# Reordering matmuls, a softplus addition and exponentials inside the chunk loop of a two-layer selective scan

## The diff under test

It moves jobs within the lists and adds or drops none. On TensorE `x_proj(0)` goes from behind unit 2's `v_second` to between its two v parts, in the place of an `out_proj` part; `dt_proj` goes from unit 4 to unit 3; the `out_proj` parts go one or two places later; `n_sum(0)` goes from the end of unit 12 (behind `u_block(1)`) to between unit 12's two v parts. On VectorE `softplus_sum` goes from inside unit 4 (ahead of the boundary product `first`) to the jobs ahead of unit 5, and `residual` goes from unit 5 to unit 6. On ScalarE `exps(0, 0, 4)` goes ahead of `ut_copy(1)`.

```diff
--- before.py
+++ after.py
@@ -635,8 +635,8 @@
                      ("own", exps(3, 8, N)),
                      ("pre", conv_out(1)),
                      ("front", ut_copy(0)),
+                     ("front", exps(0, 0, 4)),
                      ("front", ut_copy(1)),
-                     ("front", exps(0, 0, 4)),
                      ("front", exps(0, 4, 8)),
                      ("front", ut_copy(2)),
                      ("own", seed(1)),
@@ -882,25 +882,26 @@
 
             amid = [(0, "own", z_part(0, 0)),
                     (1, "own", z_part(1, 0)),
-                    (2, "late", out_proj(0, 0)),
-                    (3, "late", out_proj(1, 0)),
+                    (2, "front", x_proj(0)),
+                    (3, "late", out_proj(0, 0)),
                     (4, "back", n_sum(2)),
                     (5, "pre", x_part(0, 0)),
                     (6, "pre", x_part(1, 0)),
                     (7, "pre", conv(0, 0)),
                     (8, "back", n_sum(3)),
                     (9, "pre", conv(2, 0)),
-                    (10, "pre", conv(3, 0))]
+                    (10, "pre", conv(3, 0)),
+                    (12, "own", n_sum(0))]
 
             items = [(0, "own", z_part(0, 1)),
                      (0, "back", n_sum(1)),
                      (1, "own", z_part(1, 1)),
-                     (2, "late", out_proj(0, 1)),
-                     (2, "front", x_proj(0)),
                      (2, "front", x_proj(1)),
                      (2, "pre", x_transpose),
-                     (3, "late", out_proj(1, 1)),
-                     (4, "front", dt_proj),
+                     (3, "late", out_proj(0, 1)),
+                     (3, "front", dt_proj),
+                     (4, "late", out_proj(1, 0)),
+                     (4, "late", out_proj(1, 1)),
                      (5, "pre", x_part(0, 1)),
                      (6, "pre", x_part(1, 1)),
                      (7, "pre", conv(0, 1)),
@@ -911,7 +912,6 @@
                      (10, "pre", conv(3, 1)),
                      (11, "front", u_block(0)),
                      (12, "front", u_block(1)),
-                     (12, "own", n_sum(0)),
                      (13, "front", u_block(2)),
                      (14, "front", u_block(3)),
                      (15, "front", mid_state)]
@@ -1024,8 +1024,6 @@
                     dve.tensor_tensor_scan(a[:, to], a[:, to], v[:, to], 0.0,
                                            ALU.mult, ALU.add).then_inc(s["scan_done"], 1)
                 h_end = da[et][:, b, :, BT - 1]
-                if u == 4 and there("front", c):
-                    softplus_sum(g + 1, c + 1)
                 if b < NB - 1:
                     dve.wait_ge(s["scan_done"], 2 * NU * g + 2 * u + 2)
                     dve.tensor_tensor(first[:, et, :], a0[et][:, b + 1, :], h_end, ALU.mult
@@ -1077,7 +1075,8 @@
             items = [(1, "back", gate(1)),
                      (3, "own", zero_carry),
                      (5, "back", gate(2)),
-                     (5, "late", residual),
+                     (5, "front", softplus_sum),
+                     (6, "late", residual),
                      (7, "front", correction),
                      (8, "front", step_size),
                      (9, "back", gate(3)),
```

## The computation

```python
xz = jnp.einsum('bld,ed->ble', rmsnorm(x), in_w); xb, z = split(xz)
xb = silu(causal_conv4(xb) + cb)
dbc = jnp.einsum('ble,re->blr', xb, xp_w)          # delta (16), B (16), C (16)
delta = softplus(einsum('blr,er->ble', dbc[..., :16], dtw) + dtb)
dA = exp(delta[..., None] * -exp(a_log))
mi = delta[..., None] * Bm[:, :, None, :] * xb[..., None]
# for each t:  v = 0.6 v + mi;  h = dA h + v;  y = sum_n h C
y = (y + dp * xb) * silu(z)
x = x + einsum('ble,de->bld', y, out_w)
```

## The kernel as it stood

| what | value |
|---|---|
| median of 3 executions | 2616.17 us (2605.25 to 2618.51) |
| profiled execution | 2605.25 us, its span 2603.2 us |
| busy TensorE / VectorE / ScalarE / GpSimd | 2199.8 / 1916.5 / 1777.7 / 1921.9 us |
| one chunk in the middle: VectorE's start of unit 1 to the same in the next chunk | 1306.44 to 1370.70, 64.3 us |
| mean granted clock of TensorE | 0.926 |

### Its profile

How to read it: one execution, slowest core, us unless ns; L and a number is a source line. 1 busy time by engine, 2 the same in 40 slices (tenths; PEclk the granted TensorE clock), 3 DMA queues, 4 the chain that set the end, 5 groups by cost and what they waited for, 6 DMA issues and landing times. The chain is left out here.

```text
span 2603.2 us, 35595 instructions
## 1 busy us (share of the span) xinstructions
PE 2199.8 (85%) x10344; PEld 1254.4 (48%) x10344; DVE 1916.5 (74%) x3026; ACT 1777.7 (68%) x3962; POOL 1921.9 (74%) x1039
## 2 busy tenths in 40 slices
PE   5989998988998988898899899988988856259993
PEld 3444544444444444454444455444544425236662
DVE  1788888887878888878888888888888864652222
ACT  6877877777878778878778788777887733112223
POOL 0688888888888888878888888888888870017773
PEclk8999999999999999999999999999999866569997
DMA  4488988888989889889888989888898886305556
GB/s 142 79 149 156 165 161 156 158 155 152 167 151 167 164 166 166 164 147 178 160 162 160 166 151 168 162 159 155 157 164 162 156 135 207 108 23 103 102 101 157
DMA packets 294127, 388.04 MB, mean 149 GB/s; under 512 B 16800, under 2 KB 206496, under 8 KB 293984
## 3 DMA queue, kind: packets, MB, share of 16 engines
q0 software_dynamic: 215120, 255.89, 63.6%
q1 hardware_dynamic: 77344, 130.65, 14.9%
q10 hardware_dynamic: 1584, 0.54, 0.1%
HBM read 122.26 MB, written 34.08 MB: 60 GB/s over the span
## 5 line engine op out<-in xcount | busy, mean ns | idle before, releaser
L1126 POOL TENSOR_TENSOR da<-da,cb 128x1024 f32<-128x1024 f32 x512 | 1395.9, 2726 | 229.0 <-DVE first L1031 172.5
L1024 DVE TENSOR_TENSOR_SCAN da<-da,pv 128x512 f32<-128x512 f32 x1024 | 1193.9, 1207 | 17.7
L577 ACT ACTIVATE da<-dl,rate 128x256 f32<-128x256 f32 x2048 | 853.7, 495 | 120.0 <-PE pY L843 113.8
L815 PE MATMUL pv<-mv,ut 64*128 64x256 f32 x4096 | 743.6, 441 | 61.4 <-DVE da L1024 46.8
L815 PEld LDWEIGHTS pv<-mv,ut 64*128 64x128 f32 x4096 | 319.3, 191 | 486.6 <-issue 227.7
L689 PE MATMUL pp<-xnT,w_in 128*128 128x256 f32 x1024 | 309.5, 429 | 21.6 <-ACT dl L527 19.7
L720 PE MATMUL pp<-xb,wdiag 128*128 128x256 f32 x1024 | 276.8, 399 | 26.6 <-ACT xb L461 26.6
L1018 DVE TENSOR_TENSOR pv<-pv,first 128x16 f32<-128x16 f32 x512 | 91.3, 178 | 232.0 <-PE pv L815 216.2
L1157 POOL DMA_DIRECT2D da<-da x128 | 196.6, 1536 | 81.7 <-DMA da<-da 81.1
L843 PE MATMUL pY<-da,ident 128*128 128x256 f32 x512 | 160.8, 441 | 112.8 <-DMA da<-da 112.4
L689 PEld LDWEIGHTS pp<-xnT,w_in 128*128 128x128 f32 x1024 | 186.5, 202 | 133.5 <-issue 82.0
(11 more groups left out here) (163 smaller groups left out, 2614.3 us busy)
## 6 DMA issues: line engine op xcount, KB each, us to landing
da<-da POOLq DMA_DIRECT2D x128, 1024.0 KB, 8.7
cb<-c_rows SPq DMA_DIRECT2D x128, 512.0 KB, 6.3
da<-da POOLq DMA_DIRECT2D x128, 512.0 KB, 5.5
da<-da POOLq DMA_DIRECT2D x128, 256.0 KB, 6.8
xo<-seq SPq DMA_DIRECT2D x32, 256.0 KB, 2.8
seq<-xo SPq DMA_DIRECT2D x32, 256.0 KB, 5.0
w<-in_w SPq DMA_DIRECT2D x16, 512.0 KB, 5.3
x_in<-seq SPq DMA_DIRECT2D x31, 256.0 KB, 4.9
```

The source lines that it names most:

```text
L577: ins_ = act.activation(da[et][:, :, n, :], dl[q][:, et, :].rearrange("p (b t) -> p b t", b=NB), ACT.Exp, scale=rate[c // NC][:, et, n:n + 1])
L815: return pe.matmul(pv[u % 2][:, to, k * HT:(k + 1) * HT], ut[q][b][rows, et * P:(et + 1) * P], mv[q][b][rows, to, 0:HT], start=True, stop= ...
L1024: dve.tensor_tensor_scan(a[:, to], a[:, to], v[:, to], 0.0, ALU.mult, ALU.add).then_inc(s["scan_done"], 1)
L1126: pool.tensor_tensor(h, h, cb[:, b, :], ALU.mult).then_inc(s["p_done"], 1)
```

## Forecast, written ahead of the run

No engine is always busy; TensorE's pauseless work in a chunk's first five units, handing v over late, sets the pace. About 0.7 us gained in about 30 chunks is 21 us: 2616 less 21, about 2596 us, range 2566 to 2624.

## Measured

Slower: a run takes 2.7% more time than it did.

The changed kernel takes 2689.1 us (median of 4 executions, 2679.94 to 2692.67) against 2617.3 us: ratio 1.027, 95% interval 1.023 to 1.032. It is 72 us slower, 2.7%, where about 21 us less were forecast, and lies outside the range of 2566 to 2624 us. The profiled execution took 2684.61 us, its span 2682.7 us.

A forecast was written before the change was run, and what follows sets the result against it.

The forecast's parts named there:

- ScalarE's wait of 2.45 us for it: Chunk loop: dt_proj one unit earlier should remove this wait and the 1.68 us VectorE stands before softplus_sum.
- softplus_sum behind the boundary product: Unit 4: moving softplus_sum behind the boundary product should let GpSimd start that unit earlier; no separate size given.
- x_proj(0) wait 1.0 us for xc: Unit 2, before v's second half: TensorE stands 1.0 us, leaving about 0.7 us of gain at unit 6.
- forecast gain of 21 us: Whole kernel: about 0.7 us of gain at unit 6 in about 30 chunks.
- three sources the sum drew on: Moves of dt_proj, softplus_sum and residual; with residual one unit later, VectorE would be about 2 us ahead at unit 5.
- n_sum(0) wait about 1.3 us for its last addition: n_sum(0), some 2.2 us earlier: TensorE would wait about 1.3 us, absorbed by waiting at the chunk's start; counted nothing.
- The rival with both new waits on the path and 2631 us: TensorE's waits of 1.0 and 1.3 us lower its clock; each chunk loses about 0.5 us; chance of slower 0.17.

## Afterwards

### Why the prediction was wrong

The main cause of the 2.7% is dt_proj's wait for a PSUM buffer. dt_proj writes both of the two pp buffers, and one of them is still being read by ScalarE's xnT_scale, which stands behind six exponentials (exps(1, 10, N)) in ScalarE's list. In unit 3 TensorE gets there first and stands 1.7 us (42.9 us in 25 times between 300 and 2000 us). In 16 of 26 chunks in the middle it then also ran at the lower clock: in one where that happened v_first took 0.5 us more and n_sum(2) 0.9 more. With xnT_scale moved ahead of those exponentials, and nothing else, the changed kernel took 2608.4 us, with dt_proj alone put back 2613.0 us, against 2689.1 us changed and 2606 to 2617 us before.

The kernel before shows how little room there was. Its copy xnT (L453) ends at 1317.36, and dt_proj (L759) starts 1.29 us later, which is also the median of the 26 chunks; one unit earlier, behind the out_proj part of 1315.26, dt_proj would start at about 1316.3, a microsecond before the buffer is free.

```profile
1316.54 0.82 ACT L453 ACTIVATE xnT<-pp,prm 128x256 f32<-128x256 f32 x2
...
1315.26 1.13 PE L862 MATMUL pD<-w_out,y 128*128 128x256 f32 x4
...
1318.65 1.13 PE L759 MATMUL pp<-dbc,w_dt 32*128 32x256 f32 x8
```

Point by point:

- The prediction had dt_proj, one unit earlier, take away ScalarE's wait of 2.45 us for it. This is the step that failed. The wait only fell to about 1.3 us (32.3 us in 24 times between 300 and 2000 us), for dt_proj could not run before xnT_scale, and that had not moved. The sum treated dt_proj as ready once dbc was, and put the wait for the buffer it writes at nothing. The price is not the wait alone. TensorE was the engine that the stretch waited for, so it went straight to VectorE, whose wait for unit 4's v grew from 0.62 to 4.8 us (medians of 26 chunks). Nor was the gain there once the wait was gone: with xnT_scale earlier ScalarE no longer waited for dt_proj, and the kernel was level with the one before (ratio 1.001), with softplus_sum still slow.
- The prediction put softplus_sum behind the boundary product so that GpSimd starts earlier. That is what hurts, a second failed step: VectorE's addition, with both operands in SBUF, then stands until GpSimd's multiply of 2.34 us is done, 3.26 us instead of 1.22. Ahead of the product it takes 1.20 us. Putting it back alone gave 2651.6 us, a ratio of 1.014 instead of 1.027; putting it back together with dt_proj gave another 1.2% over dt_proj back alone. The Trainium skill, SBUF — State Buffer, § Who interferes with whom, states the rule: a VectorE instruction with two SBUF inputs contends with a GpSimd instruction that reads SBUF, and "Issue order, not op shape, decides who blocks." The trace agrees in both orders: with GpSimd first (1367.95 to 1370.29) VectorE ended at 1371.38; with an operation of VectorE on two SBUF inputs first, at 1308.92, GpSimd's multiply at 1309.08 took 3.28 us instead of 2.34.
- The prediction had x_proj(0) wait 1.0 us for xc. Right in kind and near in size: 1.3 us (31.0 us in 24 times between 300 and 2000 us).
- The forecast gain of 21 us for the whole was to come from dt_proj, softplus_sum and residual. With only x_proj, out_proj and residual moved the kernel took 2590.4 us, ratio 0.991, about 25 us less than the kernel before. That this is near 21 us is chance: of the three sources the sum drew on, two were not in that kernel, and out_proj's later places had no gain in the sum.
- The prediction had n_sum(0) wait about 1.3 us for its last addition, absorbed by the wait of 2.1 us at the chunk's start, and counted nothing. The wait was 1.9 us (median), and the granted clock behind one of them 0.50, but the wait at the chunk's start did go: there n_sum(1) waited in all 26 middle chunks before, 70 us together, and in 9 of the changed kernel, 11 us. The part as a whole does not cost: with n_sum(0) and the early exponentials put back the changed kernel took 2728 us, 39 us more, and n_sum(1) waited in all 26 chunks again. The rival with both new waits on the path and 2631 us had the right direction, but not the cause.
- The changed kernel does hold a gain, though not the one forecast: with dt_proj and softplus_sum put back it took 2575.1 us, 1.3% faster than before.

So the other parts of the change gain 0.9 to 1.3% together. Against this softplus_sum's place takes 1.2 to 1.3%, and dt_proj's place 2.7 to 2.9% (1.027 less 0.999, and 1.014 less 0.987); 2.6% came back when only its wait was taken away (1.027 less 1.001). Why the early n_sum(0) and exponentials save 39 us in the changed kernel, but without dt_proj's wait and the slow softplus_sum only 0.4%, within the noise, stays open.

### What to carry to other kernels

Before moving a matmul earlier, ask for everything that holds it: its inputs, and also the reader that must empty the buffer it writes. Where buffers go round in a fixed order, the reader's place in the other engine's list may have to move too. A job that may have to wait is costly on the engine that others wait for: here a wait of 1.7 us cost up to 1.4 us more where the clock fell behind it. And in this kernel a VectorE addition of two SBUF tensors belonged ahead of the instruction that releases GpSimd, not behind it.

### What the runs showed of the hardware

- In the chunk shown of the changed kernel a stand of 1.7 us in front of dt_proj was followed by a granted clock of 0.51 for about 3 us, and one of 1.95 us in front of n_sum(0) by 0.50 for about 5 us. The same stand did not always do so: behind the 1.7 us n_sum(2) took more than 1.5 us in 16 of 26 chunks and 1.13 us, its time at full clock, in 10. Behind the waits of 1.1 to 1.45 us in front of x_proj the next v part took 0.70 us, its time at full clock, in all 26. What a stand of TensorE costs is thus not in proportion to its length: where the clock fell, the 1.7 us cost 1.4 us more in the two jobs behind them.
- VectorE's two-input operation and GpSimd's multiply did not share: in the two overlaps shown the one that started first ran at full speed and the other stood for it, 3.27 against 1.22 us on VectorE and 3.28 against 2.34 us on GpSimd.
